# Who issues the two row transfers of each head group: SyncE or ScalarE

**Profiler page.** One profiled execution on the slowest core, in us unless ns is written; L12 is line 12 of the kernel. 1 busy time (PEld: TensorE's weight loads), 2 busy tenths in 40 slices (PEclk: granted clock), 3 DMA queues, 4 the chain that ended last, 5 costly groups with the idle time before them and its releaser, 6 DMA issues. The chain is left out here.

```text
span 817.0 us, 14154 instructions
## 1 busy us (share of the span) xinstructions
PE 724.0 (89%) x4828; PEld 425.7 (52%) x4829; DVE 504.8 (62%) x956; ACT 418.1 (51%) x836; POOL 273.0 (33%) x367
## 2 busy tenths in 40 slices
PE   6659888889989989989998897998899999999992
PEld 2212222323323323544554553544699999999992
DVE  4458677599889888678677785737433333333330
ACT  2127667466667666656556565531344444444430
POOL 4353245023322412412311101112255555555542
PEclk9758999899999999999999999999999999999996
DMA  7898817412811620633765534241123333232231
GB/s 152 253 294 219 273 42 231 131 53 59 232 67 23 181 69 2 177 97 102 234 170 177 129 106 130 79 156 53 27 40 47 51 50 45 48 52 46 46 40 19
DMA packets 48942, 89.92 MB, mean 110 GB/s; under 512 B 9575, under 2 KB 34155, under 8 KB 47727
## 3 DMA queue, kind: packets, MB, share of 16 engines
q1 hardware_dynamic: 36266, 64.42, 27.1%
q0 software_dynamic: 11136, 23.17, 13.4%
q10 hardware_dynamic: 1492, 1.70, 1.0%
HBM read 54.07 MB, written 34.15 MB: 108 GB/s over the span
## 5 line engine op out<-in xcount | busy, mean ns | idle before, releaser
L840 ACT ACTIVATE probs<-score_k 128x512 f32<-128x512 f32 (+3 forms) x512 | 245.8, 512 | 177.9 <-PE score_k L1337 89.4
L1124 DVE TENSOR_REDUCE neg_max<-score_q 128x2 f32<-128x1024 f32 (+3 forms) x256 | 256.7, 1016 | 97.7 <-PE score_q L1318 50.3
L1337 PE MATMUL score_k<-w 99*128 99x512 bf16 (+3 forms) x384 | 140.9, 367 | 28.3 <-DMA w<-max_rows 21.1
L1318 PE MATMUL score_q<-w 97*128 97x512 bf16 (+3 forms) x384 | 143.3, 381 | 8.1 <-DVE neg_max L1124 7.4
L1571 PE MATMUL up<-h_t,up_weights 128*128 128x128 f32 x1248 | 147.4, 277 | 0.0
L1571 PEld LDWEIGHTS up<-h_t,up_weights 128*128 128x128 f32 x1248 | 144.1, 194 | 0.1
L1318 PEld LDWEIGHTS score_q<-w 97*128 97x128 bf16 x384 | 38.3, 101 | 117.1 <-DVE neg_max L1124 63.1
L1699 DVE TENSOR_TENSOR g_t<-up,silu 128x512 f32<-128x512 f32 x39 | 27.0, 692 | 102.5 <-ACT silu L1608 102.5
L1602 ACT ACTIVATE up_weights<-w 128x2048 f32 x39 | 74.4, 1911 | 17.2 <-issue 7.8
L1608 ACT ACTIVATE silu<-up 128x512 f32<-128x512 f32 x39 | 23.3, 597 | 111.7 <-PE up L1571 111.7
L1337 PEld LDWEIGHTS score_k<-w 99*128 99x128 bf16 x384 | 38.0, 99 | 80.4 <-ACT probs L840 29.1
(11 more groups left out here) (204 smaller groups left out, 857.0 us busy)
## 6 DMA issues: line engine op xcount, KB each, us to landing
w<-in_w POOLq DMA_DIRECT2D x24, 512.0 KB, 4.8
w<-ka_d SPq DMA_DIRECT2D x3, 1536.0 KB, 11.8
w<-qa_d SPq DMA_DIRECT2D x3, 1536.0 KB, 9.6
x<-in_x SPq DMA_DIRECT2D x8, 512.0 KB, 7.4
ka_d<-w SPq DMA_DIRECT2D x4, 768.0 KB, 7.4
qb_d<-w SPq DMA_DIRECT2D x8, 384.0 KB, 3.1
w<-qb_d SPq DMA_DIRECT2D x2, 1536.0 KB
qb_stack<-qb_d SPq DMA_DIRECT2D x2, 1536.0 KB, 9.9
```

The source lines that it names most:

```text
L840: nc.scalar.activation(probs[:, e % PT_QUADS, i, q0:S], score_k[n % SK_BUFS][:, q0:S], ACT.Exp, scale=SCALE[is_b(cc)]).then_inc(exp_done, 1)
L1124: nc.vector.tensor_reduce(neg_max[:, h // GH, (h - 1) % GH * NT + t:h % GH * NT + t + 1:NT], score_q[pair % SQ_PAIRS][:, :, 0:width], AX.X ...
L1318: ins = nc.tensor.matmul(bank[:, 0:width], stacks(c)[0][0:ROWS_MAX, h, t * P:(t + 1) * P], stacks(c)[1][0:ROWS_MAX, kv(c, h), 0:width], st ...
L1337: ins = nc.tensor.matmul(score_k[n % SK_BUFS][:, q0:S], stacks(cc)[1][0:ROWS_EXP, kv(cc, h), kt * P:(kt + 1) * P], stacks(cc)[0][0:ROWS_EX ...
```

**Starting point.**

| what | value |
| --- | --- |
| time, median of 3 runs (lowest to highest) | 815.53 us (812.67 to 816.23) |
| time of the profiled execution; its span | 818.77 us; 817.0 us |
| busy over the span: TensorE, VectorE, ScalarE | 724.0, 504.8, 418.1 us |
| busy from 225 to 300 us (cross attention, 75 us): TensorE, VectorE, ScalarE | 68.71, 67.81, 49.26 us |
| busy from 460 to 545 us (causal attention, 85 us): TensorE, VectorE, ScalarE | 75.15, 56.95, 49.11 us |
| busy share of the 16 DMA engines from 60 to 150 us, and from 225 to 300 us | 0.72, 0.26 |

**Reference program.**

```python
x = x + tanh(g_xattn[0]) * xattn(ctx, ctx, layernorm(x), mask, Wv, Wk, Wq, Wo, bo)
x = x + tanh(g_ffn[0])   * ffn(layernorm(x), ...)

# xattn: energy = q k^T ; attn = softmax(energy / 16) ; out = (attn v) Wo^T + bo
# ffn:   scores = q k^T / 4, causal ; probs = softmax ; x = x + (probs v) wo^T
#        top 2 of 8 experts per token, out = sum of silu(h w1^T) * (h w3^T) w2^T * weight
```

**Patch.** ScalarE issues the two transfers of a group itself, on its own queue, right behind its gathering instructions and a wait for their end; SyncE no longer waits for the gathering nor issues these transfers. Everything else stays.

```diff
@@ SyncE @@
             def run(c, beside):
                 for j in steps(c, beside):
-                    if found := group_behind(j, GH, c):
-
-                        cc, g = found
-                        wait(sp, max_gathered, cc * NG + g + 1)
-                        for i, row in enumerate(MAX_ROWS):
-                            sp.dma_start(stacks(cc)[0][row:row + 1, GH * g:GH * (g + 1), :],
-                                         max_rows[i * GH * NT:(i + 1) * GH * NT, g, :]).then_inc(max_row_in[g], 16)
                     for f, piece in beside.get(j, ()):
                         f(piece)
@@ ScalarE @@
                                 ins = nc.scalar.activation(max_rows[:, g, at], max_blocks[at, g, :], ACT.Copy)
                             ins.then_inc(max_gathered, 1)
+                            act.wait_ge(max_gathered, cc * NG + g + 1)
+                            for n, row in enumerate(MAX_ROWS):
+                                act.dma_start(stacks(cc)[0][row:row + 1, GH * g:GH * (g + 1), :],
+                                              max_rows[n * GH * NT:(n + 1) * GH * NT, g, :]).then_inc(max_row_in[g], 16)
```

**After the run.** New time over old: 1.0261, so slower.

The changed kernel took 839.38 us (median of 4 runs, 834.12 to 841.17) against 815.88 us before: ratio 1.0261, 95% interval 1.0224 to 1.0297 (ratios here and below are the measured ones with their intervals; the quotient of the two medians is 1.029). It is slower, by more than the range had allowed (806 to 835 us). One execution of a kernel further down (one transfer, ScalarE) took 944.27 us at a granted clock of 0.736, and its ratio leaves that one out. The profiled execution has a span of 836.5 us, 19.5 us more than before.

A forecast was written before the change was run, and what follows sets the result against it. The prediction took the attention to be bound by a ring of TensorE, VectorE and ScalarE with little slack. It summed 815.5 + 16 (ScalarE's issues) - 9 (row waits) = 822.5 us and forecast 822 us, range 806 to 835.

The forecast's parts named there:

- a ring with little slack: Attention up to 545 us: TensorE's score_k needs a bank ScalarE emptied; TensorE and VectorE about nine tenths busy, 225 to 300 us.
- The first exponential behind an issue: After the gathering ending near 225.5 us: pushed by 1.2 us, it ends near 227.2 us, score_k 0.8 us late or more.
- The loss: ScalarE's two issues, 1.16 us a group, delay exponentials and TensorE: 0.5 us in each of 32 groups, 16 us.
- idle time that would make it up: In the attention ring, part of score_k's lateness of 0.8 us or a little more is made up, leaving 0.5 us a group.
- The gain: TensorE's row waits, 21.1 and 8.7 us: a queue apart from SyncE's large transfers and busy time gives back 9 us.
- The strongest case for a faster kernel: Ring slack hides issues (0.1 us a group, 3 us), 20 us of row waits go: 798 us; chance of over 0.5% faster 0.3.

The follow-up runs named there:

- one transfer, ScalarE: The changed kernel with both rows of a group in one transfer issued by ScalarE, in place of two: 824.04 us, ratio 1.0061.

**Why the prediction had the direction right and the size wrong.**

The main cause has two parts, and their costs add up. The first is the hold: the two issues keep ScalarE from its exponentials for 1.18 us in each of 32 groups, and TensorE, whose next product needs a bank that an exponential empties, waited 31.8 us for them in place of 7.1. A hold of this kind alone, three unread transfers issued by ScalarE (1.32 us a group) with the rows left on SyncE, made the kernel before 1.8% slower. The second is that the rows, the two small transfers of a group, lost their lead over SyncE's large ones: with the hold in place and SyncE waiting until the rows had landed, the loss was 1.1% and not 2.6%. So the hold is worth some 1.1 to 1.8 of the 2.6%, and the lost lead the remaining 0.8 to 1.5.

- What binds. That TensorE, VectorE and ScalarE form a ring with little slack, so that a late ScalarE holds TensorE: right. The first exponential behind an issue was forecast to make the next product 0.8 us late; the wait for ScalarE rose by 24.7 us, 0.77 us a group.
- The loss, forecast as 0.5 us a group and 16 us in all. As a wait for ScalarE it was too small (24.7 us), since the prediction took part of its 0.8 us off for idle time that would make it up. As a net cost it was not: the hold alone cost 9 to 15 us (1.1 to 1.8%). The idle time that made up for it was TensorE's wait for the rows, and that was booked a second time, as the gain of the new queue. Two unread transfers on ScalarE show the two apart: 18.1 us more wait for ScalarE and 13.6 us less for rows whose path had not changed.
- The gain, 9 us of the 30 us of row waits, because "a queue of its own spares the rows the place behind those large transfers and behind a busy SyncE": this step failed, and by the runs its sign was wrong. The waits for the rows fell by 5.6 us only, to 24.2 us. The hold alone leaves 10.8 us of them (three unread transfers), and the hold with the rows' lead given back 12.7 us, so taking the rows off SyncE's queue, and with it their lead, added 11.5 to 13.4 us of waits where 9 were to come back. The median landing stayed at 1.7 us, and the longest rose from 7.0 to 10.8 us. In the kernel before, SyncE stopped for the gathering and issued the rows ahead of its next load, so they had the lead. In the changed kernel SyncE runs ahead: near 71 us the rows left 5 us behind a load of 1,536 KB and the smaller ones that follow it, and TensorE stood for 8.0 us. When SyncE stopped for the gathering again without issuing the rows, its loads left together with the rows, the row waits rose to 35.1 us and the time to 858.79 us.
- Not in the sum: the clock. TensorE's busy time rose by 5.6 us for the same instructions. After two stands of 2.1 us near 462 and 465 us, its granted clock was at half for at least the 4 us from 466.5 us.
- The strongest case for a faster kernel asked for exponentials that hide the issue and for two thirds of the row waits to go. Neither came.

The direction came out right although one of the two terms had the wrong sign, because the forecast loss was larger than the gain set against it.

The Trainium skill, "DMA: Bandwidth & Descriptors", section "Issuing engines are not separate DMA queues", says that transfers started by ScalarE, SyncE or GpSimd all run on the same 16 DMA engines, and that starting them on several engines saves issue time alone. The trace agrees in that the median landing is 1.7 us on either queue. Here even the issue time was no saving, since SyncE does no work of the ring and ScalarE does.

Open: how much of the lost lead is SyncE running ahead and how much the second queue. The rows issued from a third engine, with ScalarE untouched, were not tried. The split between hold and lead is known no closer than the two runs put it, and their intervals overlap (1.0134 to 1.0225 with three unread transfers, 1.0037 to 1.0189 with SyncE waiting for the landing). Nor does the length of the hold alone give the price: with both rows in one transfer, moving it from SyncE to ScalarE cost 2.3%, for a hold of 0.62 us a group.

**What to carry to other kernels.**

An issue of 0.58 us is not free on an engine whose next instruction releases a bank that TensorE needs: each of the 64 issues added 0.39 us to TensorE's wait for ScalarE (24.7 us), of which 0.14 to 0.23 us stayed in the time (9 to 15 us); so look at what stands right behind the issue, not at the engine's busy share (51% here). One queue in order is also a priority, worth 0.8 to 1.5% here: before moving a small urgent transfer off it, see which large ones it is ahead of. Do not book the same idle time twice: a delay ahead of a wait shortens that wait by itself, whatever else the change does to it. And try fewer issues before another engine: both rows in one transfer on SyncE took 804.24 us, 1.7% less than before.

**What the runs showed of the hardware.**

The time to issue differed from transfer to transfer: the rows took ScalarE a median of 588 ns and up to 1,512 ns, the unread transfers to memory 384 ns when there were two and 439 ns when there were three (by the mean 431 and 435 ns), and both rows in one transfer 622 ns, hardly more than one of them. What makes the long ones long, no run here shows.
